# A fused transformer block on eight cores: fill work interleaved tile by tile, the last chunk's output products joined in one pass, causal masks moved to GpSimd

## The edit

It has four parts.

- **Fill order.** A group's two tiles of 128 tokens no longer alternate product by product. Tile 0 takes its four products of a piece, and tile 1 takes its own of the piece before; each tile has its own semaphore and is copied out when it is complete. No filling is done in the first pair of heads of chunk 1.
- **Projections first.** In chunks 2 and 3, the z groups of earlier chunks come ahead of the h groups of the chunk just left.
- **The last chunk.** Its groups become one pass over all eight PSUM banks: each weight piece is loaded once and used for all four tiles of 128 tokens, and z is read from SBUF where it lies. ScalarE and VectorE copy out four banks each.
- **Masks.** The multiplication by the triangle moves from VectorE to GpSimd, which also issues the stores and the loads of the denominators.

```diff
+    stg2 = at("stg2", (128, 4, 512), F32, base0 + 8 * KB)
...
-    fill_groups = [[], groups_of("h", 0), groups_of("h", 1) + groups_of("z", 0),
-                   groups_of("h", 2) + groups_of("z", 1) + groups_of("z", 2)]
-    tail_groups = groups_of("h", 3) + groups_of("z", 3)
-    all_groups = [g_ for l_ in fill_groups for g_ in l_] + tail_groups
+    fill_groups = [[], groups_of("h", 0), groups_of("z", 0) + groups_of("h", 1),
+                   groups_of("z", 1) + groups_of("z", 2) + groups_of("h", 2)]
+    all_groups = [g_ for l_ in fill_groups for g_ in l_]
...
-    fill_at = [(n_, r_) for n_, g_ in enumerate(all_groups) for r_ in range(products_in(g_[0]))]
+    for l_ in fill_groups:
+        fill_first.append(len(fill_at))
+        for g_ in l_:
+            n_ = group_no[g_]
+            k_ = pieces_in(n_)
+            for q_ in range(k_ + 2):
+                if q_ < k_:
+                    fill_at += [(n_, 0, -1)] * (q_ == 0 and g_[0] == "h")
+                    fill_at += [(n_, 0, 4 * q_ + f_) for f_ in range(4)]
+                if 1 <= q_ <= k_:
+                    fill_at += [(n_, 1, -1)] * (q_ == 1 and g_[0] == "h")
+                    fill_at += [(n_, 1, 4 * q_ - 4 + f_) for f_ in range(4)]
...
     def fill_range(c, hp, j):
         tot_c = fill_first[c + 1] - fill_first[c]
+        skip = 1 if c == 1 else 0
         head = 6 if c >= 1 else 0
         wts = [160 + 512 - lo_of(c, k) for k in range(steps_of[c])]
-        rest = tot_c - 16 * head
+        rest = tot_c - (16 - skip) * head
         def upto(hp2, j2):
+            hp2 -= skip
+            if hp2 < 0:
+                return fill_first[c]
...
     stream = []
...
-    stream += [("g", n_, q_) for g_ in tail_groups for n_ in (group_no[g_],)
-               for q_ in range(8 if g_[0] == "h" else 4)]
+    stream += [("zt", 0, q_) for q_ in range(8)] + [("ht", 0, q_) for q_ in range(16)]
...
+            if p[0] == "zt":
+                e.dma_start(out=wst[:, sl, 0:2048].rearrange("p (h v) -> p h v", h=2),
+                            in_=wo_sc.rearrange("p (h v) -> p h v", h=2)[:, :, p[2] * 1024:p[2] * 1024 + 1024]
+                            ).then_inc(s_pc[sl], 16)
+                return
+            if p[0] == "ht":
+                f = 2 * p[2]
+                e.dma_start(out=wst[:, sl, 0:2048].rearrange("p (h v) -> p h v", h=2),
+                            in_=w2t_sc.rearrange("p (h v) -> p h v", h=2)[:, :, f * 512:f * 512 + 1024]
+                            ).then_inc(s_pc[sl], 16)
+                if f == 0:
+                    for b in range(3):
+                        e.wait_ge(s_hd[b], 16 * h_stores(b, 4))
+                e.dma_start(out=wst[:, sl, 2048:3072].rearrange("p (q f t) -> p q f t", q=2, f=2),
+                            in_=hsp[3, :, :, f:f + 2, :].rearrange("q p f t -> p q f t")
+                            ).then_inc(s_pc[sl], 16)
+                return
...
# GpSimd
+        def mask(c, hp, j):        # body as it was on VectorE
...
                 if c == 0:
+                    for j in range(steps_of[c]):
+                        mask(c, hp, j)
                     if hp >= 1:
                         denominators(c, hp - 1)
                     tern_store(e, 32 + hp)
...
                         if j == 0 and hp >= 1:
                             denominators(c, hp - 1)
-                        for n in groups_ended(fill_range(c, hp, j)):
-                            result(n)
+                        if j >= 4 * c:
+                            mask(c, hp, j)
+                        for n, t in tiles_ended(fill_range(c, hp, j)):
+                            result(n, t)
...
+        for t in range(4):
+            r0 = 1536 + t * 128
+            e.wait_ge(s_te, t + 1)
+            e.dma_start(out=o_out[r0:r0 + 128, 0:512], in_=stg2[:, t, :], accum_op=OP.add).then_inc(s_ta, 16)
+            e.wait_ge(s_fe, 2 * len(all_groups) + t + 1)
+            e.dma_start(out=o_out[r0:r0 + 128, 512:1024], in_=stg[:, t, :], accum_op=OP.add
+                        ).then_inc(s_oa[t], 16)
...
# TensorE, fill
-            ps = pp[3] if t < 0 else pp[(3, 0, 1)[t % 3]]
-            if r == 0:
+            n, t, f = fill_at[m]
+            ps = pp[3][:, t * 512:t * 512 + 512]
+            if f == (-1 if kind == "h" else 0):
                 if n == 0:
                     e.wait_ge(s_b2r, 16)
                     e.wait_ge(s_ev, 16)
-                elif t <= 0:
-                    e.wait_ge(s_fe, 2 * n)
+                else:
+                    e.wait_ge(s_fe, 2 * n - 1 + t)
...
+        def last_chunk():
+            e.wait_ge(s_fe, 2 * len(all_groups))
+            e.wait_ge(s_zn, 64)
+            for q in range(24):
+                kind, k0 = ("zt", q) if q < 8 else ("ht", q - 8)
+                i = piece_no[kind, 0, k0]
+                e.wait_ge(s_pc[i % NS], landed[i])
+                for f in range(2):
+                    for t in range(4):
+                        for hf in range(2):
+                            if kind == "zt":
+                                st = zT[:, t // 2, 2 * k0 + f, (t % 2) * 128:(t % 2) * 128 + 128]
+                            else:
+                                c0 = 2048 + (t // 2) * 512 + f * 256 + (t % 2) * 128
+                                st = wst[:, i % NS, c0:c0 + 128]
+                            b = (6, 7, 0, 1, 2, 3, 4, 5)[2 * t + hf]
+                            if q == 0 and f == 0 and t == 1 and hf == 0:
+                                e.wait_ge(s_fh, 128)
+                            w0 = hf * 1024 + f * 512
+                            ins = e.matmul(bank[b], lhsT=st, rhs=wst[:, i % NS, w0:w0 + 512],
+                                           start=(q == 0 and f == 0), stop=False)
+                ins.then_inc(s_pu, 1)
+            for t in range(4):
+                for hf in range(2):
+                    e.matmul(bank[(6, 7, 0, 1, 2, 3, 4, 5)[2 * t + hf]], lhsT=CBc("ones")[0:1, :],
+                             rhs=b2r[0:1, hf * 512:hf * 512 + 512], start=False, stop=True
+                             ).then_inc(s_tl2, 1)
...
-        for m in range(fill_first[4], len(fill_at)):
-            fill(m)
+        last_chunk()
...
# ScalarE
+        for t in range(4):
+            e.wait_ge(s_tl2, 2 * t + 1)
+            e.copy(stg2[:, t, :], bank[(6, 0, 2, 4)[t]]).then_inc(s_te, 1)
...
# VectorE: mask() is gone, result() takes one tile
+        for t in range(4):
+            e.wait_ge(s_tl2, 2 * t + 2)
+            e.wait_ge(s_oa[t], 16 * (2 * len(all_groups) // 4))
+            e.tensor_copy(stg[:, t, :], bank[(7, 1, 3, 5)[t]]).then_inc(s_fe, 1)
```

More of the change, by code:

```diff
@@ L314, in build @@
     s_pc = [sem(f"pc{k}") for k in range(NS)]
-    s_fp1, s_fh, s_pu, s_fp, s_fe = (sem(n) for n in ("fp1", "fh", "pu", "fp", "fe"))
+    s_fp1, s_fh, s_pu, s_fe, s_te, s_ta, s_tl2 = (sem(n) for n in (
+        "fp1", "fh", "pu", "fe", "te", "ta", "tl2"))
+    s_fp = [sem("fpa"), sem("fpb")]
     s_hd = [sem(f"hd{k}") for k in range(3)]
@@ L1226, in build, with pieces_in @@
+    all_groups = [g_ for l_ in fill_groups for g_ in l_]
     group_no = {g_: n_ for n_, g_ in enumerate(all_groups)}
-    def products_in(kind):
-        return 66 if kind == "h" else 32
-    fill_at = [(n_, r_) for n_, g_ in enumerate(all_groups) for r_ in range(products_in(g_[0]))]
[L1233 to L1236, removed]
+    def pieces_in(n):
+        return 8 if all_groups[n][0] == "h" else 4
@@ new lines, in build @@
+    fill_at, fill_first = [], []
+    for l_ in fill_groups:
[10 more added lines that the diff above has]
+                    fill_at += [(n_, 1, 4 * q_ - 4 + f_) for f_ in range(4)]
@@ L1239, in fill_range @@
+    fill_first.append(len(fill_at))
     def fill_range(c, hp, j):
         tot_c = fill_first[c + 1] - fill_first[c]
+        skip = 1 if c == 1 else 0
         head = 6 if c >= 1 else 0
         wts = [160 + 512 - lo_of(c, k) for k in range(steps_of[c])]
-        rest = tot_c - 16 * head
+        rest = tot_c - (16 - skip) * head
         def upto(hp2, j2):
+            hp2 -= skip
+            if hp2 < 0:
+                return fill_first[c]
             n = head * (hp2 + (1 if j2 >= 1 else 0))
-            return fill_first[c] + n + rest * (hp2 * sum(wts) + sum(wts[:j2])) // (16 * sum(wts))
+            return fill_first[c] + n + rest * (hp2 * sum(wts) + sum(wts[:j2])) // ((16 - skip) * sum(wts))
@@ L1249, in fill_range, with tiles_ended @@
         nx = (hp, j + 1) if j + 1 < steps_of[c] else (hp + 1, 0)
         return range(upto(hp, j), upto(*nx))
-    def groups_ended(rng):
-        return [fill_at[m][0] for m in rng if fill_at[m][1] == products_in(all_groups[fill_at[m][0]][0]) - 1]
+    def tiles_ended(rng):
+        return [fill_at[m][0:2] for m in rng if fill_at[m][2] == 4 * pieces_in(fill_at[m][0]) - 1]
     stream = []
@@ L1258, in build @@
         stream += [("g", n_, q_) for g_ in fill_groups[c_] for n_ in (group_no[g_],)
```

(87 more changed lines are left out.)

## The program it belongs to

```python
xn = _layernorm(x, axis=-1)
x = x + _L1_attn_ref(xn, ...) + _L1_ffn_ref(xn, ...)

# attention: 32 heads of 32, values of 64 per head, 16 virtual keys at the end
q, k, v = resid @ W_Q, resid @ W_K, resid @ W_V        # rotary on q and k
scores = einsum('bqhd,bkhd->bhqk', q, k) / SCALE
mask = arange(kv_len)[None, :] <= arange(s)[:, None] + VKV
pattern = softmax(where(mask, scores, -inf))
z = einsum('bhqk,bkhr->bqhr', pattern, v_g)
attn_out = einsum('bqhd,hdm->bqm', z, W_O)             # 2048 -> 1024

# feed-forward with ternary weights
h = gelu(x @ ternary(W1).T + b1)                       # 1024 -> 4096
ffn_out = h @ ternary(W2).T + b2                       # 4096 -> 1024
```

## Where the time went without the edit

| | before |
|---|---|
| median of 3 runs | 3019.66 us |
| profiled execution, its own time | 3002.31 us |
| span of its slowest core | 3000.5 us |
| spans of the eight cores | 2971.7 to 3000.5 us |
| TensorE matmul busy | 2345.2 us (78%) |
| ScalarE, VectorE, GpSimd busy | 1148.0, 966.5, 429.4 us |
| chain of waits by engine | PE 52%, DMA 28%, DVE 7%, issue 5%, ACT 4% |

### One profiled run, no edit

How to read it: one execution, slowest core, us unless ns; L and a number is a source line. 1 busy time by engine, 2 the same in 40 slices (tenths; PEclk the granted TensorE clock), 3 DMA queues, 4 the chain that set the end, 5 groups by cost and what they waited for, 6 DMA issues and landing times.

```text
span 3000.5 us, 47324 instructions; the slowest of 8 cores (2971.7 to 3000.5 us)
## 1 busy us (share of the span) xinstructions
PE 2345.2 (78%) x16756; PEld 1285.2 (43%) x16756; DVE 966.5 (32%) x1844; ACT 1148.0 (38%) x1932; POOL 429.4 (14%) x570
## 2 busy tenths in 40 slices
PE   4078888889887852998645879989999899888765
PEld 2077777878787721443211323333333323223222
DVE  5302212665000064766555523312223111112100
ACT  3032232232232102850033247637675567665200
POOL 0212221112121111000022311110111000111101
PEclk9589999999999855999855889989999999889998
DMA  9869999998989947998642765665566655556698
GB/s 249 177 109 167 164 173 167 170 177 157 181 158 174 204 159 197 271 307 186 184 149 90 254 215 153 169 206 153 144 158 181 206 138 148 138 147 159 199 275 211
DMA packets 166449, 541.78 MB, mean 181 GB/s; under 512 B 39616, under 2 KB 43840, under 8 KB 155088
## 3 DMA queue, kind: packets, MB, share of 16 engines
q0 software_dynamic: 61344, 228.30, 41.2%
q1 hardware_dynamic: 104160, 308.32, 33.6%
q10 hardware_dynamic: 720, 2.13, 0.2%
HBM read 1125.95 MB, written 101.71 MB: 409 GB/s over the span
## 4 chain that ended last, share of the span: by engine, by line
PE 52%; DMA 28%; DVE 7%; issue 5%; ACT 4%; DVEq 2%; POOL 1%; another core or an unknown queue 1%; SPq 0%; ACTq 0%; POOLq 0%
DMA ring<-L_W,ov_i 10%; PE p L1465 10%; PE p L1428 8%; PE p L801 8%; PE p L812 6%; PE p L1406 6%; PE p L1510 5%; DMA wbuf<-L_W 5%; DMA wst<-hsp 4%; PE p L1117 3%; DMA ring<-L_W 3%; ACT expT L1529 3%; DMA wst<-zsp 1%; PE p L1135 1%; DMA xs<-xslot 1%
## 5 line engine op out<-in xcount | busy, mean ns | idle before, releaser
L1529 ACT ACTIVATE expT<-p,shcol 128x1024 bf16<-128x1024 f32 (+5 forms) x704 | 641.9, 929 | 380.0 <-PE p L1406 364.1
L1465 PE MATMUL p<-wst 128*128 128x512 bf16 x1536 | 476.6, 409 | 133.7 <-DMA wst<-hsp 84.1
L1428 PE MATMUL p<-expT,v_ext 128*65 128x512 bf16 (+5 forms) x1408 | 389.1, 360 | 85.9 <-DVE expT L1549 79.3
L801 PE MATMUL p<-xTs,ring 128*128 128x128 bf16 x6144 | 381.1, 226 | 64.7 <-DMA ring<-L_W,ov_i 48.0
L812 PE MATMUL p<-ring,hT 128*128 128x256 bf16 x3072 | 364.5, 280 | 53.2 <-DMA ring<-L_W,ov_i 36.5
L801 PEld LDWEIGHTS p<-xTs,ring 128*128 128x128 bf16 x6144 | 371.7, 102 | 75.3 <-issue 71.6
L812 PEld LDWEIGHTS p<-ring,hT 128*128 128x128 bf16 x3072 | 305.2, 100 | 105.3 <-issue 60.3
L1549 DVE TENSOR_TENSOR expT<-expT,cb 128x256 bf16<-128x256 bf16 (+3 forms) x320 | 83.3, 264 | 717.2 <-ACT expT L1529 716.9
L1465 PEld LDWEIGHTS p<-wst 128*128 128x128 bf16 x1536 | 125.5, 101 | 351.8 <-issue 291.4
L1406 PE MATMUL p<-qrot,krot 32*128 32x512 bf16 (+5 forms) x1408 | 254.8, 359 | 16.2 <-SPq L320 12.5
L896 ACT ACTIVATE hT<-p,b1x 128x128 bf16<-128x128 f32 x512 | 146.4, 368 | 265.6 <-PE p L801 265.6
(11 more groups left out here) (213 smaller groups left out, 1805.0 us busy)
## 6 DMA issues: line engine op xcount, KB each, us to landing
ring<-L_W POOLq DMA_DIRECT2D x64, 2048.0 KB, 18.7
wst<-w2t_sc SPq DMA_DIRECT2D x128, 512.0 KB, 4.4
wring<-L_W SPq DMA_DIRECT2D x64, 512.0 KB, 11.5
wst<-w1t_sc SPq DMA_DIRECT2D x64, 512.0 KB, 4.4
wst<-hsp SPq DMA_DIRECT2D x128, 256.0 KB, 5.2
wst<-wo_sc SPq DMA_DIRECT2D x64, 512.0 KB, 4.0
wbuf<-L_W SPq DMA_DIRECT2D x32, 512.0 KB, 4.7
wbuf<-L_W POOLq DMA_DIRECT2D x32, 512.0 KB, 4.8
```

The source lines that it names most:

```text
L801: ins = e.matmul(bank[n % 2][:, f * 128:f * 128 + 128], lhsT=ring[:, sl, c0:c0 + 128], rhs=xTs[:, j, a, :], start=(a == 0), stop=(a == 7))
L1428: ins = e.matmul(ps[0:65, k * 512 + lo:k * 512 + 512], lhsT=v_ext[0:rows, j, 2 * hp + k, :], rhs=expT[0:rows, n % 3, k, lo:512], start=(j ...
L1465: ins = e.matmul(ps[:, t2 * 512:t2 * 512 + 512], lhsT=wst[:, i % NS, c0:c0 + 128], rhs=wst[:, i % NS, (f % 4) * 512:(f % 4) * 512 + 512], ...
L1529: e.activation(expT[0:rows, n % 3, :, lo:512], pp[n % 2][0:rows, :].rearrange("p (k q) -> p k q", k=2)[:, :, lo:512], ACT.Exp, bias=eps_sh ...
```

## Measured

New time over old: 0.9739, so faster.

The changed kernel takes 2928.05 us (median of 4 runs, 2926.91 to 2935.68), and the kernel before, on the same chip, 3012.21 us. The ratio is 0.9739 with a 95% interval of 0.9693 to 0.9786: faster, inside the predicted range. The ratio is taken from executions in the chip's fast state alone, while the medians given here keep the slower ones (such as 3153.81 us of the kernel before), so a quotient of two medians can differ from the ratio beside it.

What follows compares the result with a forecast made beforehand. The prediction took the old tail to be bound by its loads, with TensorE the limit once joined. Its terms, 73 + 55 + 25 - 30 - 10 = 113 us less than about 3008, gave 2895 us, range 2835 to 2970 us.

Steps and rivals of the forecast that it cites:

- the tail: Last stage's tail, 178 us and bound by its loads: the joined pass takes 105 us instead, 73 us less.
- the filling: Waits for h just stored (39.6 us) and for the copy out of PSUM (30.5 us) go: 55 us less.
- chunk 0: TensorE waits 61.9 us for masks behind VectorE's ternary work; on GpSimd they pass it: 25 us less.
- slower masks: Chunks 1 to 3: masks about double VectorE's time on GpSimd, perhaps half of 240 felt: 30 us more.
- The clock term: A TensorE with fewer gaps may get a lower clock than 0.91: 10 us more.

## Afterwards

### Why the prediction was right, and which of its terms were not

The prediction was 2895 us, in a range of 2835 to 2970 us, and 2928 us was measured. It added up 73 us less for the tail, 55 for the filling and 25 for chunk 0, and 30 us more for slower masks and 10 for a lower clock. Direction and range were right. Of these five terms one was right, the tail. The two of the filling and of the masks were both too small, by 47 and 80 us with opposite signs, and nearly cancelled: that the total came within 33 us is luck in this part.

**The main cause of the gain is the tail, and this term was right.** The prediction called the old tail bound by its loads (DMA engines 92% busy) and counted 73 us less from loading each weight once. The tail went from 177.5 to 108.3 us, 69 us. Put alone into the kernel before, the joined pass gave a ratio of 0.9739, the same as the whole change. That the loads were the cause is shown: with the 48 weight loads of the old tail left out and nothing else changed, it took 117.6 us. Of the 9 us that separate it from the joined pass, the wait for h at its start is 12.0 us against 0.6 us; in the joined pass the z products come first, with weights that are already there.

**The filling was worth about 102 us, not 55.** The prediction counted waits of 39.6 us for h and of 30.5 us for the copy out of PSUM at face value. With the masks on VectorE, the new fill order brought chunks 1 to 3 from 194.4, 285.5 and 406.7 us to 190.2, 256.5 and 338.1 us. Most of it came from letting one tile run a piece behind the other: with this alone, chunks 2 and 3 took 267.8 and 348.4 us. Two things were missed. The bias product at the head of an h group waits for the same copy, in rows of its own: 3.3, 5.4 and 9.0 us in the three chunks. And each of the 13 waits of 2.6 us or more for the copy in chunks 2 and 3 came together with 3 to 7 us at half clock. One of them, in the timeline of the kernel before (L1577 copies the tile out of PSUM, L1454 is the bias product, L1465 a product of the filling), and the stretches from 2410 to 2417 and on to 2457 us (busy time of PE, PEld, DVE, ACT and POOL, granted clock, DMA share, GB/s):

```profile
2407.76 0.39 PE L1465 MATMUL p<-wst 128*128 128x512 bf16 x1
2411.29 1.01 PE L1454 MATMUL p<-b2r,cb 1*128 1x512 bf16 x2 [3.14 <-DVE stg L1577]
2412.23 1.89 PE L1465 MATMUL p<-wst 128*128 128x512 bf16 x4
```

```profile
2410.00:2417.00 7.00, 5.71 (x16) 1.60 (x16) 1.14 (x2) 1.11 (x1) 2.21 (x3) 0.55 0.83 176
2417.00:2457.00 40.00, 38.26 (x188) 12.77 (x186) 6.46 (x16) 32.20 (x33) 1.12 (x3) 1.00 0.49 140
```

Four products take 1.89 us after the wait. The granted clock is 0.55 in these 7 us, which begin inside the wait; that is mostly the 1.2 GHz level, and it is 1.00, 2.4 GHz, in the 40 us that follow. Of the shorter waits for the copy some went with a fall of the clock (1.6 us, at 2102 us) and some did not (1.7 us, at 2244 us). Over chunks 1 to 3 of the slowest core the waits that went add up to 75 us (108.9 to 34.1), and the same products became 34 us shorter (781.3 to 747.2). The Trainium skill, TensorE: Matmul & The Clock Gate, Part 1, says that "the default state is throttled, and activity releases the throttle"; the trace agrees, with 0.50 throughout chunk 0, where TensorE is busy little more than half of the time, and 1.00 from 1776 to 2810 us in the kernel with the masks on VectorE.

**The masks cost about 110 us in chunks 1 to 3, not 30.** This is why the large gain of the filling cannot be seen in the result. The prediction had the price of one mask nearly right (about double; the median went from 291 to 667 ns), but took half of the 240 masks as felt, each at its extra length alone. With the masks put back on VectorE the changed kernel took 2834 us in place of 2928, and chunks 1 to 3 fell from 210.1, 289.1 and 395.6 us to 190.2, 256.5 and 338.1 us. Over these chunks of the slowest core, waits were 70 us longer (103.7 against 34.1) and the same products 47 us longer (794.7 against 747.2), since the gaps had brought the half clock back. With every mask made twice on VectorE, so that it takes 0.66 us there, chunks 1 to 3 were 15, 17 and 18 us longer, about 50 of the 110. The other 60 us must come from what sets GpSimd apart from a slow VectorE. No run isolates that, but the traces speak for the order of GpSimd's queue. In chunk 3, 11 of the 31 waits for masks have the issue of a finished tile's store inside them, and they make up 23.7 of the 34.0 us, 1.9 to 3.1 us each; the other 20 are at most 1.2 us. In chunk 2 it is 5 waits with 10.4 of 24.1 us, in chunk 1 none, and there the longer mask explains most of the cost. The longest of them is this one (L1641 copies the tile, L1392 issues its store, L1402 is the mask, L1510 a product of the filling, L1485 a product with the values; the row of the stretch has the columns given above):

```profile
2406.93 0.69 DVE L1641 COPY stg<-p 128x512 f32<-128x512 f32 x1 [5.97 <-PE p L1510]
...
2409.52 0.88 POOL L1392 DMA_DIRECT2D o<-stg  x1 [3.05 <-issue]
2410.13 0.34 POOL L1402 TENSOR_TENSOR expT<-expT,cb 16x32 bf16<-16x32 bf16 x1
2410.61 0.25 PE L1485 MATMUL p<-expT,v_ext 16*65 16x16 bf16 x2 [3.06 <-POOL expT L1402]
```

```profile
2409.00:2416.00 7.00, 5.39 (x16) 1.72 (x17) 2.06 (x3) 1.12 (x2) 2.00 (x4) 0.51 0.53 122
```

A tile of a finished group is copied out at 2406.93; GpSimd issues its store before the next mask in program order; a mask of 16 rows comes after it, TensorE has stood for 3.06 us, and the clock is at 0.51 in the 7 us from 2409 us on. The change took the copy out of TensorE's way and put the store of the same tile in its way. This store was issued 1.9 us after its copy had ended, and the same store was as late with the masks on VectorE; why, the profile does not say. It is an exception: 45 of the 48 stores of the filling came about 0.6 us behind their copy. A usual case:

```profile
2483.73 0.69 DVE L1641 COPY stg<-p 128x512 f32<-128x512 f32 x1 [5.08 <-PE p L1510]
2485.00 0.88 POOL L1392 DMA_DIRECT2D o<-stg  x1 [2.04 <-ACT expT L1603]
2485.62 1.58 POOL L1402 TENSOR_TENSOR expT<-expT,cb 128x256 bf16<-128x256 bf16 x2
2486.72 0.39 PE L1485 MATMUL p<-expT,v_ext 128*65 128x272 bf16 x2 [2.34 <-POOL expT L1402]
```

Copy, store and the first of two masks follow one another, and TensorE goes on 3.0 us after the copy began. With the masks on VectorE only the copy (0.69 us) and a mask (0.29 us) stand in that row. A rival, that VectorE and GpSimd slow each other at SBUF, does not show in chunks 1 to 3: VectorE's 94 casts of z from 1729 to 2755 us took 418 to 422 ns, against 418 to 531 before the change.

**Chunk 0 gave 8 us, not 25.** The prediction had the masks pass the ternary work of VectorE. They do, but they now stand behind GpSimd's own issues of the denominators and of the ternary data, 2.1 us per pair of heads (1.03, 0.57 and 0.53 us), where they had stood behind 2.0 us (0.75 and 1.28). The masks themselves took longer there, two in 1.63 us beside VectorE's casts against 0.47 us on VectorE. TensorE's waits for masks went only from 61.9 to 40.3 us, and those for the exponential rose from 1.4 to 14.7 us: together 8 us less, which is the gain.

**The clock term had the wrong sign.** The prediction counted 10 us more, for a denser TensorE that would be granted a lower clock than 0.91. It is the gaps that bring it down: the densest kernel here, with the masks on VectorE and 330 of 338 us busy in chunk 3, was granted 1.00.

The sum, by stage medians: -69 for the tail, -102 for the filling, +110 for the masks in chunks 1 to 3, and -8 for chunk 0, -69 in all. The 110 us are the price of the masks beside the new filling; beside the old one they were not measured. In the profiled executions the spans of the cores fell by 72 us (2984.9 to 2913.0).

### What to carry to other kernels

A short wait of TensorE can cost more than itself: here waits that add up to 75 and 70 us went with products that took 34 and 47 us longer in all. Look at the granted clock in the few microseconds around a wait, and count the products there at half speed before saying what the wait is worth. Where it can be avoided, do not put a short operation that TensorE waits for into the queue of an engine that also waits for results and issues their stores, even if that engine is mostly idle. When parts are changed together and the sum is small, take one part back: here one of four parts hid a gain of 94 us (2928 us with it, 2834 us without).

### What the runs showed of the hardware that was not expected

- Waits of TensorE of about 3 us in an otherwise dense stretch came with 3 to 7 us at the 1.2 GHz level, in the kernel before and after alike (3.14 us and clock 0.55 in 2410 to 2417 us before, 3.06 us and 0.51 in 2409 to 2416 us after). With the longest waits in chunks 2 and 3 at 0.5 us but for some 1 us at their starts, the clock stayed at 2.4 GHz for 1034 us in the kernel with the masks on VectorE.
- In chunk 0, the masks on GpSimd and the casts on VectorE took longer beside each other. The cast of z in the kernel before, and then in the kernel after:

```profile
L1568 DVE CAST zT<-zstg x128: 418/420/531, 1524.6 to 2761.2; 64x512 bf16<-64x512 f32 x128
```

```profile
L1633 DVE CAST zT<-zstg x128: 418/421/1740, 1518.8 to 2756.5; 64x512 bf16<-64x512 f32 x128
```

The longest cast went from 531 to 1740 ns, and in chunk 0 two casts beside two masks took 1.61 us instead of 0.85; in chunks 1 to 3 none took over 422 ns. The Trainium skill, SBUF — State Buffer, Who interferes with whom, says that casts of VectorE and GpSimd's instructions can exclude each other at a shared pair of ports; the numbers of chunk 0 agree with it.
- The eight last stores were issued one behind the other from 2902.0 us on, with a median of 9.0 us from issue to landing and 11.6 us at most. The joined pass ends 23 us after its last product (2902.2 to 2925.3 us), where the old tail needed 12 us (2988.9 to 3000.5 us).
